# A depthwise convolution on TensorE: its band matrices and output banks held row by row instead of column by column

## The chip, the core and the metric

The kernel runs on one core of one Trainium2 chip. The metric is device time in microseconds (us) of one execution; lower is better. Times from a profile are those of one profiled execution.

## The reference, cut to what matters

```python
# x: (32, 384, 56, 56) fp32
def _gn(v, G=32, eps=1e-5):            # group norm, 12 channels a group, no affine part
    g = v.reshape(B, G, C // G, H, W)
    m = mean(g, (2, 3, 4)); s = var(g, (2, 3, 4))
    return ((g - m) / sqrt(s + eps)).reshape(v.shape)

v = _gn(x)                              # every dwconv is depthwise (one filter a channel)
out = dwconv(v, w77, 3, 3) + dwconv(v, w53, 2, 1) + dwconv(v, w35, 1, 2) \
    + dwconv(dwconv(v, w7w, 0, 3), w7h, 3, 0) + dwconv(dwconv(v, w5w, 0, 2), w5h, 2, 0) + bias
return x + out
```

All five convolutions together are one 7x7 depthwise convolution with zero padding of 3; the kernel adds the filters up once and convolves once.

## The kernel before, in words

**Layout.** The 128 partitions are 32 images times 4 quarters of an image (Q = 4, 14 rows of output each). A quarter with its 3 halo rows above and below is a slot of 20 rows by 56 columns (`IR` = 20, `SLOT`). A group of the norm has 12 channels (`CG`), loaded in three chunks of four (`CHUNK` = 4, `NCH` = 3) into `xin`, a ring of three groups (`XRING`). Loads run 8 chunks ahead (`AHEAD`).

**The convolution as matmuls.** The 56 columns are cut into 9 tiles of 6 columns (`TW`, `NT`) and a rest of 2 columns. For a channel, the normalised tile (20 rows x 6 columns = 120 values a partition, in `z`) is transposed on TensorE (`transpose`, L773, nine of them with fp32 data, and L770 for the rest) into PSUM `tps`. ScalarE copies it out as fp16 `xT` (`high`, L519), VectorE makes the fp16 remainder `xL` (`low`, L658). In `convolve` (L787) a transposed tile is the stationary operand, and the moving operand is a piece of a band matrix: 122 partitions (120 inputs and two rows for the bias), and for each an output block of 12 columns x 14 rows (`OW` = 12, `ROWS` = 14) that holds the filter taps at the right places and zeros elsewhere. Its products pile up in the PSUM bank `cps[:, h]` of one half of the image (h = 0: 27 columns from tiles 0 to 3; h = 1: 35 columns from tiles 4 to 8 and the rest). Each tile is multiplied three times: `xT` with the filter's fp16 high part and with its low part (L800, one after the other for the same tile), and `xL` with the high part (L811). So one channel has 8 + 4 matmuls in half 0, and 10 + 1 (the rest, L804) + 5 in half 1.

**Layout of bands and banks.** Before, a band piece is laid out column by column: `band` is `[P, NCH, OW, CHUNK, 2, IR]`, so the moving operand is read as 9 to 12 runs of 14 fp16 values, and a run lies 160 values after the one before. The bank is `(w r)`: all 14 rows of a column stand together, so every matmul writes one contiguous piece of the bank. At the image's edge, tile 0 writes 9 columns and tile 8 writes 11.

**Out of the banks.** VectorE adds half 0 to `xin` in place (`first_half`, L665, signals `first_done`); ScalarE copies half 1 to `y` (`second_half`, L525, `y_ready`), and GpSimd adds `y` to `xin` (L486, `sum_done`). The bank is read through `c_half`, with a step of 14 elements.

**What sets the order.** Each engine's instruction stream is written out by hand. For channel i of group g: TensorE transposes channel i + 2, then convolves channel i; VectorE does `first_half(i)`, some `statistics` (bn_stats pieces, L630, of groups g + 1 and g + 2, by the list `upto`), then `low(i + 2)`; ScalarE does `second_half(i)`, `normalise(i + 4)` (L512), `high(i + 3)`; GpSimd does its part of the normalisation of channel i + 4 (L414), the sum (L486), and the padding rows (`pads`, L406). At fixed channels of a group (`LATE` = 2, `SPREAD_AT` = 4, `VAR_AT` = 4, `ROOT_AT` = 4, `RECIP_AT` = 5, `SCALE_AT` = 5, all one later in group 0 by `late`) the statistics of the next group are aggregated, spread over partitions by a small matmul (L819) and turned into a scale and a shift.

**DMA.** Nearly all transfers are issued by SyncE (SP), in one in-order queue. For chunk k of group g (`steps`, L334) it waits until TensorE has finished the chunk (`half_done[1]`) and issues `load_band` for the next group (L291); waits for `sum_done` and stores the chunk in four DMAs (L308); waits for an earlier store and loads x for eight chunks on, in four DMAs (L318); then issues `load_bias` (L296) and `load_rest` (L301). All three band transfers of a chunk raise `band_loaded[k]`; TensorE waits for it at a chunk's first channel (L838).

**Where bands come from.** The setup (L674 to L704, VectorE) makes for each channel the summed filter as fp16 high and low parts in `strip`; GpSimd copies taps to `rstrip` (L388), ScalarE fills `bstrip` with the bias (L561). ScalarE's queue saves all three to DRAM (L545 to L565), and SP waits for the saves (`wait_saved`) before x chunk 6 and then loads the first group's bands (L324 to L330). A band load reads the DRAM strip for each of its 120 partitions from another start, so that the zero-padded taps come out shifted.

Of the kernel before, what the change touches and what calls it, by code (L numbers as in the profile page):

```python
# [5 lines left out]
def bass_groupnorm_dwconv_kernel(nc: bass.Bass, x, w77, b77, w53, b53, w35, b35, w7w, w7h, w5w, w5h, out):  # L6
# [20 lines left out]
    TW = 6  # L27
# [10 lines left out]
    CONST_AT = 96  # L38

# [12 lines left out]
    TAIL = (TW - 1) * LINE + IR - 1  # L52
# [3 lines left out]
    WIDTHS = [c1 - c0 for c0, c1 in HALVES]  # L56
    BANK = 512
# [9 lines left out]
    LATE = 2  # L67

    BANDS_AT = 6

    N_SMALL = 8
    N_EARLY = 16
# [4 lines left out]
    SPREAD_AT = 4  # L77
    VAR_AT = 4
    ROOT_AT = 4
    RECIP_AT = 5  # L80
    SCALE_AT = 5
# [16 lines left out]
    with ctx:  # L98
# [7 lines left out]
        with ExitStack() as early:  # L106
# [19 lines left out]
            strip = sb_early("strip", [NB, OW, CHUNK, 2, IR], fp16)  # L126
            rstrip = sb_early("rstrip", [NB, 3, REST, RW, CHUNK, IR], fp16)
            bstrip = sb_early("bstrip", [NB, 2, OW, CHUNK, 2, IR], fp16)
        band = sb("band", [P, NCH, OW, CHUNK, 2, IR], fp16)
        rband = sb("rband", [P, NCH, RW, CHUNK, IR], fp16)  # L130
# [127 lines left out]

        def c_half(h):

            return cps[:, h, 0:ROWS * WIDTHS[h]].rearrange("p (w r) -> p r w", r=ROWS)
# [49 lines left out]
        def _(sp):  # L311
# [8 lines left out]

            for dst, src, n in small[N_SMALL:]:
# [47 lines left out]
        def _(pool):  # L369
# [15 lines left out]
            for part, kind in enumerate((0, 1, 0)):  # L385
                for w in range(REST):
                    taps = strip[:, OW - TAPS + PAD - w:, :, kind, IR - TAPS:]
                    filled = nc.gpsimd.tensor_copy(rstrip[:, part, w, 0:TAPS - PAD + w, :, IR - TAPS:], taps)  # L388
# [83 lines left out]
            def steps(g):  # L472
                late = 1 if g == 0 else 0
                for i in range(CG):
# [15 lines left out]
                    if i - late == SCALE_AT and not last_group(g):  # L490
# [12 lines left out]
        def _(act):  # L503
# [24 lines left out]
            for dst, src, n in small[:N_SMALL]:  # L528
# [15 lines left out]
            act.wait_ge(strip_ready, 1)  # L544
            act.dma_start(bass.AP(taps_strip.tensor, 0, [[RECORD, NB], [1, RECORD]]),  # L545
                          strip[:, :, :, :, :]).then_inc(strip_saved, 16)

            act.dma_start(bass.AP(taps_strip.tensor, NB * RECORD, [[LINE, 1], [1, TAIL]]),
# [323 lines left out]
```

## Time and profile before

| | us |
|---|---|
| median of 3 runs | 1270.35 (1260.5 to 1273.53) |
| the profiled execution | 1273.32 |
| its span in the profile | 1271.5 |
| TensorE matmul busy | 1194.0 (94%) |
| TensorE weight load busy | 1180.1 (93%) |
| VectorE busy | 1129.2 (89%) |
| GpSimd busy | 1042.2 (82%) |
| ScalarE busy | 1037.6 (82%) |

All five rows are above 80%, so busy shares alone don't say what bounds the kernel. TensorE's matmuls are pipelined: the duration of one (some 240 ns) overlaps with those behind it, and what counts is the distance between starts.

### The profile page before, as it was taken

What the parts mean: (1) busy time and instruction counts of PE and PEld (TensorE: products, weight loads), DVE (VectorE), ACT (ScalarE), POOL (GpSimd) and SP (SyncE); (2) the same over time, 40 slices, a digit from 0 to 9 for tenths busy, and PEclk for the clock granted to TensorE, in tenths of its full rate; (3) what the DMA queues carried; (4) which work ended last, traced back from release to release, by engine and by line L of the source; (5) the groups of instructions that cost most, each with busy time, mean ns of one, the idle gap of its engine ahead of it and who ended that gap; (6) DMA issues with size and microseconds to landing.
All of it is one profiled execution on the core that took longest, in us unless ns stands there. A gap on an engine that the chain in (4) does not pass through costs nothing.

```text
span 1271.5 us, 37631 instructions
## 1 busy us (share of the span) xinstructions
PE 1194.0 (94%) x14656; PEld 1180.1 (93%) x14656; DVE 1129.2 (89%) x1726; ACT 1037.6 (82%) x1195; POOL 1042.2 (82%) x1463
## 2 busy tenths in 40 slices
PE   0699999999999999999999999999999999999998
PEld 0699999999999999999999999999999999999997
DVE  6689999999999989898989889898989998989965
ACT  2578888888888888888888888888888888888886
POOL 5578888888888888888888888888888888888885
PEclk9899999999999999999999999999999999999999
DMA  9989999999999999999999999999999999999653
GB/s 356 293 299 347 348 359 344 351 355 347 353 340 338 332 334 336 335 334 333 340 342 329 330 337 339 335 334 329 347 329 343 341 340 334 332 337 337 255 203 153
DMA packets 137667, 416.40 MB, mean 327 GB/s; under 512 B 15347, under 2 KB 27092, under 8 KB 137492
## 3 DMA queue, kind: packets, MB, share of 16 engines
q1 hardware_dynamic: 135952, 412.07, 89.9%
q8 instruction: 117, 1.92, 0.6%
q10 hardware_dynamic: 1540, 1.93, 0.4%
q14 instruction: 58, 0.48, 0.1%
HBM read 258.24 MB, written 155.71 MB: 326 GB/s over the span
## 4 chain that ended last, share of the span: by engine, by line
PE 33%; DMA 33%; SPq 26%; DVE 5%; issue 2%; ACTq 0%; ACT 0%; POOL 0%; POOLq 0%
DMA rband<-rest_strip 30%; PE cps L800 16%; SPq L308 15%; PE tps L773 9%; SPq L318 8%; PE cps L811 7%; DVE xL L658 2%; DVE bns L630 2%; SPq L291 1%; SPq L296 1%; DMA xin<-in_x_dram 1%; DMA bias_strip<-bstrip 1%; DVE xin L665 1%; DMA bia<-in_L_conv_b_dram 1%; PE tps L770 1%
## 5 line engine op out<-in xcount | busy, mean ns | idle before, releaser
L800 PE MATMUL cps<-band,xT 122*128 122x168 f16 (+2 forms) x6912 | 642.8, 238 | 32.5 <-DMA rband<-rest_strip 31.9
L486 POOL TENSOR_TENSOR xin<-xin,y 128x490 f32<-128x490 f32 x383 | 436.9, 1141 | 167.6 <-ACT y L525 159.4
L800 PEld LDWEIGHTS cps<-band,xT 122*128 122x128 f16 x6912 | 524.0, 98 | 44.8 <-DMA rband<-rest_strip 44.4
L658 DVE TENSOR_TENSOR xL<-tps,xT 120x1152 f16<-120x1152 f32 x384 | 515.3, 1342 | 6.8 <-ACT xT L519 6.8
L519 ACT ACTIVATE xT<-tps 120x1280 f16<-120x1280 f32 x384 | 469.9, 1224 | 13.4 <-PE tps L770 13.1
L773 PE MATMUL tps<-ident,z 128*120 128x128 f32 x3456 | 443.1, 274 | 8.2 <-ACT z L512 4.9
L630 DVE BATCH_NORM_STATS2 bns<-xin 128x6 f32<-128x448 f32 x672 | 388.8, 614 | 49.1 <-DMA xin<-in_x_dram 48.7
L525 ACT ACTIVATE y<-cps,chan 128x490 f32<-128x490 f32 x383 | 256.7, 670 | 185.5 <-PE cps L811 185.5
L773 PEld LDWEIGHTS tps<-ident,z 128*120 128x120 f32 x3456 | 374.5, 138 | 9.3 <-ACT z L512 7.1
L512 ACT ACTIVATE z<-xin,norm 128x720 f32<-128x720 f32 x384 | 377.1, 982 | 0.4 <-PE tps L770 0.3
L811 PE MATMUL cps<-band,xL 122*128 122x168 f16 (+2 forms) x3456 | 368.5, 233 | 0.0
L665 DVE SCALAR_TENSOR_TENSOR xin<-cps,chan,xin 128x378 f32<-128x378 f32 x384 | 233.3, 608 | 52.9 <-PE cps L811 32.3
L414 POOL TENSOR_SCALAR z<-xin,norm 128x360 f32<-128x360 f32 x384 | 246.8, 643 | 14.9 <-PE tps L770 8.6
L811 PEld LDWEIGHTS cps<-band,xL 122*128 122x128 f16 x3456 | 255.2, 99 | 0.0
L406 POOL TENSOR_SCALAR xin<-xin,inside,norm 128x672 f32<-128x672 f32 x191 | 172.4, 903 | 0.2
L770 PE MATMUL tps<-ident,zr 128*120 128x128 f16 x384 | 84.4, 220 | 0.3 <-POOL zr L435 0.3
L804 PE MATMUL cps<-rband,xT 120*128 120x70 f16 x384 | 77.1, 201 | 0.0
L424 POOL TENSOR_SCALAR zf<-xin,norm 128x160 f32<-128x160 f32 x96 | 60.3, 628 | 0.0
L429 POOL CAST zr<-zf 128x320 f16<-128x320 f32 x96 | 43.2, 450 | 13.2 <-POOL zf L424 0.8
L770 PEld LDWEIGHTS tps<-ident,zr 128*120 128x120 f16 x384 | 51.5, 134 | 0.6 <-POOL zr L435 0.6
L435 POOL TENSOR_TENSOR zr<-zf,zr 128x160 f16<-128x160 f32 x96 | 47.1, 491 | 0.1
L819 PE MATMUL cps<-spread,same 128*128 128x12 f32 x64 | 10.6, 240 | 30.5 <-DVE spread L638 30.5
(73 smaller groups left out, 185.8 us busy)
## 6 DMA issues: line engine op xcount, KB each, us to landing
out_dram<-xin SPq DMA_DIRECT2D x380, 392.0 KB, 5.5
xin<-in_x_dram SPq DMA_DIRECT2D x192, 560.0 KB, 6.7
xin<-in_x_dram SPq DMA_DIRECT2D x192, 476.0 KB, 8.0
band<-taps_strip SPq DMA_DIRECT2D x96, 450.0 KB
rband<-rest_strip SPq DMA_DIRECT2D x96, 93.8 KB
band<-bias_strip SPq DMA_DIRECT2D x96, 7.5 KB
out_dram<-xin SPq DMA_DIRECT2D x4, 196.0 KB, 2.3
bias_strip<-bstrip ACTq DMA_DIRECT2D x1, 720.0 KB, 9.2
```

Source lines behind the costliest of these rows:

```text
L308: eng.dma_start(dst, xin[q::Q, g % XRING, k * CHUNK + i0:k * CHUNK + i1, HALO:HALO + PIX]).then_inc(x_stored[k], 16)
L414: nc.gpsimd.tensor_scalar(z_tiles(n, NT_ACT, NT), x_tiles(g % XRING, i, NT_ACT, NT), norm[:, g % XRING, 0:1], norm[:, g % XRING, 1:2], ALU ...
L486: nc.gpsimd.tensor_tensor(xs, xs, y[:, i % 2, :].rearrange("p (r w) -> p r w", w=WIDTHS[1]), ALU.add).then_inc(sum_done, 1)
L512: nc.scalar.activation(z_tiles(n, 0, NT_ACT), x_tiles(g % XRING, i, 0, NT_ACT), ACT.Identity, bias=norm[:, g % XRING, 1:2], scale=norm[:, ...
L519: nc.scalar.activation(xT[0:KP, i % 3, :], tps[0:KP, i % 2, 0:(NT + 1) * P], ACT.Copy).then_inc(hi_ready, 1)
L525: nc.scalar.activation(y[:, i % 2, :].rearrange("p (r w) -> p r w", w=WIDTHS[1]), c_half(1), ACT.Identity, scale=chan[:, n:n + 1]).then_in ...
L630: return nc.vector.bn_stats(bns[:, s, :], xin[:, g % XRING, k * CHUNK:(k + 1) * CHUNK, at:at + STAT])
L658: nc.vector.tensor_tensor(xL[0:KP, i % 3, :], tps[0:KP, i % 2, 0:NT * P], xT[0:KP, i % 3, 0:NT * P], ALU.subtract).then_inc(lo_ready, 1)
L665: nc.vector.scalar_tensor_tensor(out=xs, in0=c_half(0), scalar=chan[:, n:n + 1], in1=xs, op0=ALU.mult, op1=ALU.add).then_inc(first_done, 1)
L773: nc.tensor.transpose(tps[0:KP, i % 2, t * P:(t + 1) * P], z[:, i % 2, t * KP:(t + 1) * KP], ident[:, :])
L800: nc.tensor.matmul(dst[:, col:col + cols, :], xT[0:KB, i % 3, t * P:(t + 1) * P], mats[part][:, off:off + cols, :], start=(t, part) == (sp ...
L811: last = nc.tensor.matmul(dst[:, col:col + cols, :], xL[0:KB, i % 3, t * P:(t + 1) * P], mats[0][:, off:off + cols, :], start=False, stop= ...
```

## The change

- `strip`, `band`, `bstrip` and `rstrip`, `rband` are laid out row by row: `band` is `[P, NCH, ROWS, CHUNK, 2, OW]`, and a moving operand is 14 runs of 12 fp16 values. `rband` has one more column (6 in place of 5).
- The banks are laid out row by row, with one column more a half (`PITCHES` = 28 and 36), so that each piece starts at an even column and is an even number of columns wide: tile 0 writes 10 columns in place of 9, tile 8 writes 12 in place of 11. A matmul writes 14 runs of 12 fp32 values, one bank row apart.
- `convolve` goes over a half's tiles in three passes: `xT` with all high parts, `xT` with all low parts, `xL` with the high parts.
- A band transfer is three DMAs: 96 partitions of the inner 16 input rows (2688 bytes each), and for the two rows at either edge 12 partitions each, of which after the first group only two output rows are loaded (384 bytes each); the zeros that stand there from the first group stay. So five DMAs a chunk raise `band_loaded` (`N_BAND`).
- SP issues bias and rest with the band, ahead of the store.
- The saves move from ScalarE's queue to SP's, behind the first three x chunks; the first group's bands are loaded one chunk each before x chunks 4, 5 and 6.
- Five of the ten weight loads are on each queue (before: two on SP's, eight on ScalarE's).
- 20 transposes of the identity (`N_AWAKE`) are put on TensorE before the first real one.
- `late` is gone: every group has `LATE` = 3, `SPREAD_AT` = `VAR_AT` = `ROOT_AT` = 5, `RECIP_AT` = `SCALE_AT` = 6, and `N_EARLY` is 14 instead of 16. VectorE waits for the saves before its first statistics of group 1, not behind them.

```diff
-    LINE = CHUNK * 2 * IR
-    RLINE = CHUNK * IR
-    RECORD = OW * LINE
-    RUN = OW * LINE
-    RWINDOW = RW * RLINE
-    RRECORD = 3 * REST * RWINDOW
+    LINE = CHUNK * 2 * OW
+    RLINE = CHUNK * (RW + 1)
+    RECORD = IR * LINE
+    RUN = ROWS * LINE
+    RRECORD = 3 * REST * IR * RLINE
+    RRUN = ROWS * RLINE
...
+    PITCHES = [w + 1 for w in WIDTHS]
+    LEFT = (0, 1)
...
-    LATE = 2
-
-    BANDS_AT = 6
-
-    N_SMALL = 8
-    N_EARLY = 16
+    LATE = 3
+
+    SAVES_AT = NCH
+    BANDS_AT = {NCH + 1: 0, NCH + 2: 1, NCH + 3: 2}
+    N_AWAKE = 20
+
+    N_SMALL = 5
+    N_EARLY = 2 * PER
...
+        def c_rows(h):
+
+            return cps[:, h, 0:ROWS * PITCHES[h]].rearrange("p (r w) -> p r w", w=PITCHES[h])
+
         def c_half(h):
-
-            return cps[:, h, 0:ROWS * WIDTHS[h]].rearrange("p (w r) -> p r w", r=ROWS)
+            return c_rows(h)[:, :, LEFT[h]:LEFT[h] + WIDTHS[h]]
...
+        def load_rows(eng, g, k, r0, r1, o0, o1):
+
+            dst = band[r0 * TW:r1 * TW, k, o0:o1, :, :, :].rearrange("p r c a w -> p (r c a w)")
+            eng.dma_start(dst, bass.AP(taps_strip.tensor, (g * NCH + k) * RECORD + (r0 + o0) * LINE,
+                                      [[LINE, r1 - r0], [1, TW], [1, (o1 - o0) * LINE]])).then_inc(band_loaded[k], 16)
+
         def load_band(eng, g, k):
-            dst = band[0:KP, k, :, :, :, :].rearrange("p r c a w -> p (r c a w)")
-            eng.dma_start(dst, bass.AP(taps_strip.tensor, (g * NCH + k) * RECORD,
-                                      [[1, IR], [LINE, TW], [1, RUN]])).then_inc(band_loaded[k], 16)
+
+            load_rows(eng, g, k, EDGE, IR - EDGE, 0, ROWS)
+            if g == 0:
+                load_rows(eng, g, k, 0, EDGE, 0, ROWS)
+                load_rows(eng, g, k, IR - EDGE, IR, 0, ROWS)
+            else:
+
+                load_rows(eng, g, k, 0, EDGE, ROWS - EDGE, ROWS)
+                load_rows(eng, g, k, IR - EDGE, IR, 0, EDGE)
...
             dst = rband[0:KR, k, :, :, :].rearrange("p r c w -> p (r c w)")
             eng.dma_start(dst, bass.AP(rest_strip.tensor, (g * NCH + k) * RRECORD,
-                                      [[RWINDOW, 3 * REST], [1, IR], [1, RWINDOW]])).then_inc(band_loaded[k], 16)
+                                      [[RLINE, KR], [1, RRUN]])).then_inc(band_loaded[k], 16)
...
             for e in range(AHEAD):
-                if e == BANDS_AT:
-                    wait_saved(sp)
-                    sp.dma_start(chan[:, :], bass.AP(chan_dram.tensor, 0, [[0, P], [1, C]])).then_inc(chan_loaded, 16)
-                    for k in range(NCH):
-                        load_band(sp, 0, k)
-                        load_bias(sp, 0, k)
-                        load_rest(sp, 0, k)
+                if e == SAVES_AT:
+                    save()
+                if e in BANDS_AT:
+                    k = BANDS_AT[e]
+                    if k == 0:
+                        wait_saved(sp)
+                        sp.dma_start(chan[:, :], bass.AP(chan_dram.tensor, 0, [[0, P], [1, C]])).then_inc(chan_loaded, 16)
+                    load_band(sp, 0, k)
+                    load_bias(sp, 0, k)
+                    load_rest(sp, 0, k)
                 wait_zeroed(sp, e)
                 load(e // NCH, e // NCH, e % NCH)
...
                     if not last_group(g):
                         wait(sp, half_done[1], g * CG + (k + 1) * CHUNK)
                         load_band(sp, g + 1, k)
+                        load_bias(sp, g + 1, k)
+                        load_rest(sp, g + 1, k)
...
                         load(g2, g2 % XRING, k2)
-                    if not last_group(g):
-                        load_bias(sp, g + 1, k)
-                        load_rest(sp, g + 1, k)
...
             for t in range(NT):
                 h = 0 if t < NT_FIRST else 1
                 reach = W - (t + 1) * TW - PAD
-                a, b = max(reach, 0), min(reach + OW, W)
-                spans[h].append((t, a - HALVES[h][0], b - a, a - reach))
+
+                col = reach - HALVES[h][0] + LEFT[h]
+                spans[h].append((t, col, min(OW, PITCHES[h] - col)))
...
-                    dst = cps[:, h, 0:ROWS * WIDTHS[h]].rearrange("p (w r) -> p w r", r=ROWS)
-                    for t, col, cols, off in spans[h]:
-                        for part in range(2):
-                            nc.tensor.matmul(dst[:, col:col + cols, :], xT[0:KB, i % 3, t * P:(t + 1) * P],
-                                             mats[part][:, off:off + cols, :], start=(t, part) == (spans[h][0][0], 0), stop=False,
+                    dst = c_rows(h)
+                    for part in range(2):
+                        for t, col, cols in spans[h]:
+                            nc.tensor.matmul(dst[:, :, col:col + cols], xT[0:KB, i % 3, t * P:(t + 1) * P],
+                                             mats[part][:, :, 0:cols], start=(t, part) == (spans[h][0][0], 0), stop=False,
                                              skip_group_check=True)
...
             share_triples(0, True).then_inc(quad_ready, 1)
+            for t in range(N_AWAKE):
+
+                nc.tensor.transpose(tps[:, 1, 0:P], ident[:, :], ident[:, :])
             transpose(0, 0)
```

## Rows read from the trace of the kernel before

**Rows 1.** Busy by stage: window, us, each engine's busy us, TensorE clock, DMA share, GB/s
```profile
20.00:30.00 10.00, 0.00 (x0) 0.00 (x0) 9.96 (x20) 1.23 (x4) 3.46 (x3) 1.00 1.03 409
100.00:385.00 285.00, 284.60 (x3547) 284.43 (x3546) 270.63 (x411) 249.13 (x287) 248.65 (x350) 1.00 0.95 349
424.00:1200.00 776.00, 750.69 (x9230) 739.51 (x9229) 702.55 (x1068) 647.84 (x745) 646.45 (x907) 1.00 0.94 335
```

**Rows 2.** A wait of TensorE, 424 to 1200 us: us in total, times, longest
```profile
PE cps L800 <- DMA rband<-rest_strip: 24.7, 53, 1.2
```

**Rows 3.** SP's queue in order of time, around 250 and at 540 us
```profile
250.23 0.80 SPq L291 DMA_DIRECT2D band<-taps_strip  x1
252.21 3.27 SPq L308 DMA_DIRECT2D out_dram<-xin  x4
255.53 3.15 SPq L318 DMA_DIRECT2D xin<-in_x_dram  x4
258.72 0.60 SPq L296 DMA_DIRECT2D band<-bias_strip  x1
259.37 0.79 SPq L301 DMA_DIRECT2D rband<-rest_strip  x1
...
539.79 2.49 SPq L291 DMA_DIRECT2D band<-taps_strip  x1
```

**Rows 4.** TensorE in order of time, one channel: start, us from first start to last end
```profile
534.86 1.15 PE L773 MATMUL tps<-ident,z 128*120 128x128 f32 x9
535.84 0.22 PE L770 MATMUL tps<-ident,zr 128*120 128x128 f16 x1
535.89 0.74 PE L800 MATMUL cps<-band,xT 122*128 122x126 f16 x8
536.48 0.44 PE L811 MATMUL cps<-band,xL 122*128 122x126 f16 x4
536.75 0.92 PE L800 MATMUL cps<-band,xT 122*128 122x168 f16 x10
537.50 0.20 PE L804 MATMUL cps<-rband,xT 120*128 120x70 f16 x1
537.54 0.52 PE L811 MATMUL cps<-band,xL 122*128 122x168 f16 x5
537.90 1.15 PE L773 MATMUL tps<-ident,z 128*120 128x128 f32 x9
```

**Rows 5.** Groups of instructions by shape: busy us, mean ns of one, idle before
```profile
L800 PE MATMUL cps<-band,xT 122*128 122x168 f16 x5376 | 542.0, 241 | 0.0
L811 PE MATMUL cps<-band,xL 122*128 122x168 f16 x2688 | 321.5, 236 | 0.0
```

**Rows 6.** DMA issues (KB each, us to landing): the page
```profile
out_dram<-xin SPq DMA_DIRECT2D x380, 392.0 KB, 5.5
xin<-in_x_dram SPq DMA_DIRECT2D x192, 560.0 KB, 6.7
xin<-in_x_dram SPq DMA_DIRECT2D x192, 476.0 KB, 8.0
band<-taps_strip SPq DMA_DIRECT2D x96, 450.0 KB
rband<-rest_strip SPq DMA_DIRECT2D x96, 93.8 KB
```

**Rows 7.** The start, all engines in order of time
```profile
11.92 0.36 DVE L675 TENSOR_TENSOR outer<-k7h,k7w 96x196 f32<-96x196 f32 x1 [8.30 <-DMA bia<-in_L_conv_b_dram]
18.23 11.15 DVE L630 BATCH_NORM_STATS2 bns<-xin 128x6 f32<-128x448 f32 x21
35.98 2.17 PE L773 MATMUL tps<-ident,z 128*120 128x128 f32 x9 [4.92 <-ACT z L512]
46.60 1.23 PE L800 MATMUL cps<-band,xT 122*128 122x126 f16 x8 [6.72 <-DMA rband<-rest_strip]
47.62 0.73 PE L811 MATMUL cps<-band,xL 122*128 122x126 f16 x4
```

More of the change, by code:

```diff
@@ L38, in bass_groupnorm_dwconv_kernel @@
     CONST_AT = 96
+    EDGE = 2
+    N_BAND = 5
     NT_ACT = 6
@@ L125, in bass_groupnorm_dwconv_kernel @@
             chcol = sb_early("chcol", [NB, CHUNK], fp32)
[L126 to L130, printed above, removed]
+            strip = sb_early("strip", [NB, IR, CHUNK, 2, OW], fp16)
+            rstrip = sb_early("rstrip", [NB, 3, REST, IR, CHUNK, RW + 1], fp16)
+            bstrip = sb_early("bstrip", [NB, 2, ROWS, CHUNK, 2, OW], fp16)
+        band = sb("band", [P, NCH, ROWS, CHUNK, 2, OW], fp16)
+        rband = sb("rband", [P, NCH, ROWS, CHUNK, RW + 1], fp16)
         y = sb("y", [P, 2, ROWS * WIDTHS[1]], fp32)
@@ L489, in steps @@
                         rest_low(g2, i2 // CHUNK)
-                    if i - late == SCALE_AT and not last_group(g):
+                    if i == SCALE_AT and not last_group(g):
                         pool.wait_ge(recip_ready, g + 2)
@@ L593, in steps @@
                     if not last_group(g):
-                        if i - late == ROOT_AT:
+                        if i == ROOT_AT:
                             standard_deviation(g + 1)
@@ L696, in _ @@
             dve.wait_ge(strip_zeroed, 1)
-            hi, lo = [strip[:, OW - TAPS:, :, part, IR - TAPS:].rearrange("p b c a -> p c a b") for part in range(2)]
+            hi, lo = [strip[:, IR - TAPS:, :, part, OW - TAPS:].rearrange("p a c b -> p c a b") for part in range(2)]
             scaled = kabs[:, :, :].rearrange("p c (a b) -> p c a b", b=TAPS)
@@ L724, in steps @@
                 first = g == 0
-                late = 1 if first else 0
                 more = [g + d < GROUPS for d in range(3)]
@@ L734, in steps @@
                 for i in range(CG):
-                    if more[1] and i - late == SPREAD_AT:
+                    if more[1] and i == SPREAD_AT:
                         dve.wait_ge(half_done[0], g * CG + i + 1)
@@ L739, in steps @@
                     first_half(g, i)
-                    if more[1] and i - late == VAR_AT:
+                    if more[1] and i == VAR_AT:
                         variance(g + 1)
-                    if more[1] and i - late == RECIP_AT:
+                    if more[1] and i == RECIP_AT:
                         reciprocal(g + 1)
@@ L746, in steps @@
                             last = statistics(g + d, s)
-                    if more[1] and i - late == LATE:
+                    if more[1] and i == LATE:
                         last.then_inc(stat_step, 1)
@@ L783, in _ @@
                 reach = W - (t + 1) * TW - PAD
-                a, b = max(reach, 0), min(reach + OW, W)
-                spans[h].append((t, a - HALVES[h][0], b - a, a - reach))
+                col = reach - HALVES[h][0] + LEFT[h]
+                spans[h].append((t, col, min(OW, PITCHES[h] - col)))
             def convolve(g, i, share):
                 n = g * CG + i
-                mats = [band[0:KB, i // CHUNK, :, i % CHUNK, part, 0:ROWS] for part in range(2)]
-                rest = rband[0:KR, i // CHUNK, :, i % CHUNK, 0:ROWS]
+                mats = [band[0:KB, i // CHUNK, :, i % CHUNK, part, :] for part in range(2)]
+                rest = rband[0:KR, i // CHUNK, :, i % CHUNK, :]
                 pe.wait_ge(hi_ready, n + 1)
@@ L809, in convolve @@
                     pe.wait_ge(lo_ready, n + 1)
-                    for t, col, cols, off in spans[h]:
-                        last = nc.tensor.matmul(dst[:, col:col + cols, :], xL[0:KB, i % 3, t * P:(t + 1) * P],
-                                                mats[0][:, off:off + cols, :], start=False, stop=t == spans[h][-1][0],
+                    for t, col, cols in spans[h]:
+                        last = nc.tensor.matmul(dst[:, :, col:col + cols], xL[0:KB, i % 3, t * P:(t + 1) * P],
+                                                mats[0][:, :, 0:cols], start=False, stop=t == spans[h][-1][0],
                                                 skip_group_check=True)
@@ L837, in steps @@
                     if i % CHUNK == 0:
-                        pe.wait_ge(band_loaded[i // CHUNK], (g + 1) * 3 * 16)
-                    convolve(g, i, i - late == SPREAD_AT and not last_group(g))
+                        pe.wait_ge(band_loaded[i // CHUNK], (g + 1) * N_BAND * 16)
+                    convolve(g, i, i == SPREAD_AT and not last_group(g))
                     if there and not ahead:
```

62 lines of the change are left out of this document (30 added, 32 removed).

## The prediction, made before the changed kernel was run

> **What bounds the kernel now.** I read the busy time by stage first. From 100 to 385 us TensorE has no idle time (284.60 of 285.00 us busy); from 424 to 1200 us it stands idle for 25.3 of 776 us [rows 1]. The waits name the cause: 24.7 us in 53 waits of the convolution for the band transfers, whose last is `rband` [rows 2]. There are about 64 chunk starts in that stretch, so nearly every chunk starts late. The DMA engines are busy in both stretches (0.95 and 0.94), but they deliver 349 GB/s in the first and 335 in the second; loading alone, they reach 409 at a share of 1.03 [rows 1]. So the kernel begins bound by TensorE, uses up the lead of its 8-chunk prefetch by about 400 us, and is then bound by DMA. SP's queue shows the same: a band issue takes 0.80 us at 250 us and 2.49 us at 540 us, when the rings are full [rows 3]. What TensorE itself costs is in its order of time: one channel from transpose to transpose is 537.90 - 534.86 = 3.04 us [rows 4]. A group of 12 is 36.6 us, with the spreading matmul 36.8. VectorE is next: 270.63 of 285 us busy [rows 1], 95%, or 34.9 us a group.
>
> **The sum starts from the profiled execution**, 1273.3 us (span 1271.5 and 1.8 around it), which is 3 us above the median of the three runs. Since the late stretch, where runs can differ most, should go, I add no correction for that.
>
> **Part 1, three passes and wider pieces.** At 2.4 GHz (granted clock 1.00) 168 columns need 70 ns. Half 0's eight `xT` matmuls hold 1260 columns, 525 ns, and take 590 (536.48 - 535.89); its four `xL` matmuls hold 630, 262 ns, and take 270. Half 1: ten hold 1652, 688 ns, and take 750; five hold 826, 344 ns, and take 360 [rows 4]. So where one tile's high and low parts alternate, a matmul costs 7 ns over its columns, (65 + 62) / 18, and in the `xL` pass 2.7 ns, (8 + 16) / 9. The durations agree: 241 ns on average against 236, that is some 10 ns more for every second one, the low one [rows 5]. Either it is the repeated target, or the place of the low part's runs (28 bytes long, 40 bytes behind the high part's). The passes end the first; the second changes (24 bytes long, 24 behind). I take both costs as gone, 18 x 4.3 = 79 ns, and rival 2 keeps the second. The wider pieces add 14 columns for tile 0 and 14 for tile 8, three times each, and 14 for the rest: 98 columns, 41 ns. Net -38 ns a channel, x 384 = -14.6 us. The period becomes 3.01 us, a group 36.3.
>
> The unknown is the price of 14 short runs of 48 bytes in the bank, since every write in this trace is contiguous. From below: nothing, as the 12 separate runs of the read cost at most the 2.7 ns. From above: the 10 ns of the low part over its 12 runs are 0.8 ns a run; 28 matmuls of 14 runs at 0.8 are 314 ns a channel, +120 us. Less than nothing is excluded, since the array time is that of the columns. I take 0, the price of the read's runs, the nearest row; the first rival is the other end.
>
> The Trainium skill (SBUF — State Buffer, the section on the DMA port swizzle) says that SBUF is read in lines of 16 bytes and that each cross to another line pays; by that rule a low run of before, which reaches into three lines where a high run reaches into two, is what costs, the trace's 10 ns fit it, and the 24-byte runs would touch two lines either way. No row here separates it from the repeated target.
>
> VectorE's and ScalarE's reads of the banks now run along a row; both are hidden behind TensorE (ScalarE 249 of 285 us busy [rows 1]), so whatever they gain is worth 0.
>
> **Part 2, less band traffic.** Before, a chunk's bands are 450.0 + 93.8 KB [rows 6] and 7.5 for the bias: 551 KB. After: 96 x 2688 bytes, 2 x 12 x 384, 2 x 2688 and 120 x 672, together 345 KB. That is -206 KB on 93 chunks and some 150 on the first three, about -20 of 412 MB. A group needs 3 x (2072 of x + 1568 of stores + 345) KB = 12.24 MB, which in 36.3 us is 337 GB/s; before it was 12.87 MB in 36.8, 350. The supply lay at 349 while TensorE was fed and at 335 when it wasn't [rows 1]. So the demand falls from the upper to just over the lower; and 349 was supplied with the same mix of reads and writes. I take the stalls away: 25.3 us idle in 424 to 1200; each of 53 waits hides about 0.17 us more, since the last matmul before it drains (238 ns long, 72 apart), 9 us; and about 2 us outside: -36 us. What is late next is TensorE's own stream. If supply stays at 335 GB/s, a group takes 36.5, +0.2 x 31 = 6 us.
>
> The Trainium skill (DMA: Bandwidth & Descriptors, the section on why a DMA increments its semaphore by 16) says a DMA runs on the largest number of engines up to 16 that divides the outermost sizes of both sides: 10 for the old band load (20 and 120), 6 for the old rest, 16 and 15 for the new. By it the old bands load some engines by over 20% more than others and the new ones hardly do, which would make the supply higher still; the share of 0.94 while TensorE waits for DMA [rows 1, 2] agrees with uneven engines.
>
> **Part 3, SP's order.** The two new edge DMAs, priced as the bias issue at 0.5 to 0.6 us, bias (0.6) and rest (0.79) now stand between the band issue and the store [rows 3]: 0.80 + 1.1 + 0.6 + 0.79 = 3.3 us after the chunk's end, where the store could begin at 2.0. Stores and x loads behind it come 1.3 us later, once; the loads have 8 chunks of lead. The whole chunk is 3.3 + 3.3 + 3.15 = 9.8 us of SP against 12.1: cost 0. Without that cover (SP at its backlog prices) it would be a part of rival 3. The bands, on the other hand, are asked for before stores and loads.
>
> **Part 4, the start.** Now VectorE waits until 11.92 for the last weight, does 6 us of filter arithmetic and begins the statistics at 18.23, done at 29.38; transposes start at 35.98; the bands arrive only at 46.6 [rows 7]. After: three more weight loads on SP (0.45 us each) delay x by 1.3 us, but the last weight is issued by 3.2 us and, ahead of the x traffic, should land at about 6: filter done at 12. Statistics then follow x: a chunk is 2.12 MB, 5.2 us at 409 GB/s, so the third lands at about 22 and its 7 pieces (3.7 us of the 11.15) end at 25.7, -3.7 us. From there to a convolution that has its data are about 10.2 us as now (29.38 to 39.6: the 6.6 us to the first transpose, 2, 1.2 for `xT`), so 35.9. Saves (1.4 MB behind the third chunk) land at 26 to 27; the first bands, behind x chunk 3, at 33 to 34: not last. First matmul at about 36 in place of 46.6: -10.6. The 20 transposes keep the clock up: the first eight matmuls take 1.02 us (47.62 - 46.60) where they take 0.59 later [rows 4, 7], so the first channel is some 1.4 us shorter. Sum -12 us. From nothing gained but the half clock (-1) to -15 are the bounds.
>
> **Part 5, later steps and `late`.** The distance from aggregation to spreading and on stays, at one channel later; padding at channel 6 follows at once on the scale, as in group 0 now. VectorE's work per group is the same, 34.9 of 36.3 us: slack 1.4. I take 0, up to +0.3 us a group, 9 us.
>
> **Sum:** 1273.3 - 14.6 - 36 - 12 = 1210.7, so 1211 us.
>
> **Rivals.**
> 1. *Short bank runs cost.* 392 run starts a channel at 0.8 ns: 3.01 + 0.31 = 3.32 us, 1211 + 120 = 1331. It is slower than before from 63 us / (384 x 392) = 0.42 ns a run. For: no row has such writes. Against: they stay on even columns, whole pairs of fp32, and the read's runs cost nearly nothing. The Trainium skill (PSUM — Partial Sum Buffer, Specifications) says that the bank has 8-byte lines and that any access that isn't contiguous slows matmuls significantly; taken literally that is this rival. Chance 0.16.
> 2. *The low part stays dear* (it starts 8 bytes off 16): 9 matmuls x 14 runs x 0.8 = 0.10 us a channel, +39: 1250. For: no row tells place and repeat apart. Against: the runs are shorter and sit otherwise. 0.11.
> 3. *DMA still bounds*, because of tiny edge packets or x loads with stores: half of the stalls stay, +18: 1229; all of them, 1247. 0.15.
> 4. *VectorE becomes the bound* and the start gives half: +9 + 6: 1226. 0.08.
>
> **How the numbers follow.** Forecast 0.50, range of its own 1197 to 1224. Faster by over 1% (below 1257.6; about what a measurement of this kernel tells from no change): forecast and rivals 2 to 4, with a tenth of them lost to combinations, 0.79. Slower takes rival 1 but for its small prices: 0.15. Within 1%: 0.06. The range of 1190 to 1262 leaves out rival 1 and little below.
>
> **What would show it.** TensorE busy throughout from 80 us on, a channel every 3.01 us; no wait for bands after the first; SP waiting for TensorE at each chunk; high and low matmuls equally long; first matmul at 36 us; DMA at 335 to 340 GB/s. A channel of over 3.1 us with TensorE never idle would prove me wrong on the runs; waits for `rband` or for x, on DMA; a wait for `xL` or the halves, on VectorE.

## The result, and the profile after

| | before | after |
|---|---|---|
| median of 20 runs each, us | 1270.57 (1260.4 to 1278.76) | 1260.08 (1259.03 to 1261.12) |
| span of the profiled execution, us | 1271.5 | 1258.2 |

The ratio is 0.992, with a 95% interval of 0.990 to 0.994: 0.8% faster, where 5% was forecast. The same views as before, of the changed kernel. First the busy time by stage, to be held against [rows 1]:

```profile
100.00:385.00 285.00, 276.71 (x3450) 273.53 (x3448) 264.30 (x401) 243.42 (x279) 240.79 (x341) 1.00 0.89 325
424.00:1200.00 776.00, 754.16 (x9394) 745.60 (x9392) 720.27 (x1087) 664.86 (x759) 656.61 (x921) 1.00 0.88 320
```

The change of character stands in one comparison. Before, TensorE was never idle early and idle for 3.3% late. Now it is idle for about the same share in both stages: 8.3 of 285 us (2.9%) and 21.8 of 776 us (2.8%). The DMA share fell from 0.94 to 0.88. A loss that is the same from 100 us on isn't a supply that runs dry; it belongs to each group. The waits of TensorE between 424 and 1200 us name it (columns as in [rows 2]):

```profile
PE tps L792 <- POOL zr L476: 13.1, 20, 0.9
PE tps L795 <- DVE xL L681: 8.8, 21, 0.4
```

The band wait of [rows 2], 24.7 us, is gone from this view. Over the whole span one is left, 1.2 us at the first chunk. In its place are two waits with 20 and 21 occurrences in 776 us, that is one each in every group. Both are waits of the transposes for another compute engine: one for `xL`, the fp16 remainder that VectorE makes, and one for `zr`, the normalised rest columns, which GpSimd makes once for each chunk of four channels. The page has the two large band transfers, answering to [rows 6]:

```profile
band<-taps_strip SPq DMA_DIRECT2D x96, 252.0 KB
...
rband<-rest_strip SPq DMA_DIRECT2D x96, 78.8 KB
```

TensorE in order of time, answering to [rows 4], first one channel as it usually is, then the two places in the same group where it waits:

```profile
536.28 1.15 PE L795 MATMUL tps<-ident,z 128*120 128x128 f32 x9
537.26 0.22 PE L792 MATMUL tps<-ident,zr 128*120 128x128 f16 x1
537.32 0.72 PE L823 MATMUL cps<-band,xT 122*128 122x140 f16 x8
537.88 0.44 PE L834 MATMUL cps<-band,xL 122*128 122x140 f16 x4
538.16 0.89 PE L823 MATMUL cps<-band,xT 122*128 122x168 f16 x10
538.89 0.20 PE L827 MATMUL cps<-rband,xT 120*128 120x84 f16 x1
538.93 0.53 PE L834 MATMUL cps<-band,xL 122*128 122x168 f16 x5
539.29 1.15 PE L795 MATMUL tps<-ident,z 128*120 128x128 f32 x9
...
551.00 0.53 PE L834 MATMUL cps<-band,xL 122*128 122x168 f16 x5
551.94 1.17 PE L795 MATMUL tps<-ident,z 128*120 128x128 f32 x9 [0.41 <-DVE xL L681]
...
569.01 0.27 PE L792 MATMUL tps<-ident,zr 128*120 128x128 f16 x1 [0.64 <-POOL zr L476]
...
574.12 1.15 PE L795 MATMUL tps<-ident,z 128*120 128x128 f32 x9
```

The usual channel takes 539.29 - 536.28 = 3.01 us, as forecast. The group, from 536.28 to 574.12, takes 37.84 us, 1.5 more than the 36.3 forecast. In the usual channel the transposes start 0.36 us after the last pass; at 551.94 they start 0.94 after it, so this wait costs 0.58 us, more than the 0.41 in the bracket, because the last matmul drains meanwhile.

Why VectorE is late at 551.94 can be read in its own order of time, channel 3 of that group:

```profile
547.42 0.61 DVE L688 SCALAR_TENSOR_TENSOR xin<-cps,chan,xin 128x378 f32<-128x378 f32 x1 [0.62 <-PE cps L834]
547.95 1.15 DVE L653 BATCH_NORM_STATS2 bns<-xin 128x6 f32<-128x448 f32 x2
549.14 0.72 DVE L658 BATCH_NORM_AGGREGATE triple<-bns 128x2 f32<-128x126 f32 x1
...
549.89 0.63 DVE L661 TENSOR_TENSOR spread<-quarter,triple 128x12 f32<-128x12 f32 x1
550.45 1.34 DVE L681 TENSOR_TENSOR xL<-tps,xT 120x1152 f16<-120x1152 f32 x1
551.72 0.59 DVE L688 SCALAR_TENSOR_TENSOR xin<-cps,chan,xin 128x378 f32<-128x378 f32 x1
```

From one `first_half` to the next VectorE needs 551.72 - 547.42 = 4.30 us, in a channel that TensorE does in 3.02. The same channel of the kernel before (there channel 2):

```profile
209.27 0.61 DVE L665 SCALAR_TENSOR_TENSOR xin<-cps,chan,xin 128x378 f32<-128x378 f32 x1
209.79 0.62 DVE L630 BATCH_NORM_STATS2 bns<-xin 128x6 f32<-128x448 f32 x1
210.46 0.72 DVE L635 BATCH_NORM_AGGREGATE triple<-bns 128x2 f32<-128x126 f32 x1
...
211.21 0.17 DVE L638 TENSOR_TENSOR spread<-quarter,triple 128x12 f32<-128x12 f32 x1
211.30 1.35 DVE L658 TENSOR_TENSOR xL<-tps,xT 120x1152 f16<-120x1152 f32 x1
212.56 0.60 DVE L665 SCALAR_TENSOR_TENSOR xin<-cps,chan,xin 128x378 f32<-128x378 f32 x1
```

That is 3.29 us. The new one has a second statistics piece beside the aggregation (the list `upto` steps from 5 to 7 in channel 3), +0.53 us, and the 12-element operation of `spread` (it prepares the small matmul that spreads the statistics) takes 0.63 us instead of 0.17. GpSimd's order of time shows what it waits for, and also the cause of the second wait:

```profile
549.37 1.13 POOL L526 TENSOR_TENSOR xin<-xin,y 128x490 f32<-128x490 f32 x1 [0.35 <-ACT y L565]
...
561.59 0.26 POOL L493 TENSOR_SCALAR norm<-norm,mv 128x1 f32<-128x1 f32 x1
561.95 0.90 POOL L447 TENSOR_SCALAR xin<-xin,inside,norm 128x672 f32<-128x672 f32 x1
...
564.56 0.90 POOL L447 TENSOR_SCALAR xin<-xin,inside,norm 128x672 f32<-128x672 f32 x1
...
567.36 1.16 POOL L526 TENSOR_TENSOR xin<-xin,y 128x490 f32<-128x490 f32 x1
568.47 0.49 POOL L476 TENSOR_TENSOR zr<-zf,zr 128x160 f16<-128x160 f32 x1
```

`spread` runs from 549.89 to 550.52, and ends as GpSimd's sum does (549.37 + 1.13 = 550.50). The same holds all through the trace: in 30 of the 32 groups `spread` starts while GpSimd's sum runs, takes 0.63 to 0.64 us and ends 25 to 30 ns behind the sum; the other two take 0.17. In the second place GpSimd goes without a gap from the last step of scale and shift (561.59) through sums, two padding operations and parts of the normalisation to `zr` (568.96): scale and first padding row stand in one channel now, where before they had a channel each, and `zr`, which TensorE wants for the first channel of the next group, is the work at the end of that queue. It ends at 568.96, and the transpose that waits for it starts at 569.01.

The Trainium skill (SBUF — State Buffer, "Who interferes with whom") says that a VectorE instruction with two SBUF inputs contends with a GpSimd instruction that reads SBUF, and that the one issued first has the port until it ends. The trace agrees: `spread` has two SBUF inputs and lasts until the sum is over, while `xL`, with one input in PSUM, takes its 1.34 us beside any GpSimd work (1.33 to 1.36 us in all groups).

### The profile page after: what moved, and what is told of

It reads as the page before. It is cut to its first block, busy times and chain, and to the rows that moved or that the text cites. A ratio compares the mean times of both kernels' runs of the same rounds, so it can differ in the third digit from the quotient of the medians.

```text
span 1258.2 us, 37862 instructions
## 1 busy us (share of the span) xinstructions
PE 1183.2 (94%) x14676; PEld 1168.1 (93%) x14676; DVE 1138.9 (91%) x1726; ACT 1044.6 (83%) x1195; POOL 1040.8 (83%) x1463
## 4 chain that ended last, share of the span: by engine, by line
PE 68%; DVE 11%; POOL 8%; issue 5%; ACT 4%; DMA 2%; SPq 1%; ACTq 0%; POOLq 0%
PE cps L823 28%; PE tps L795 23%; PE cps L834 14%; DVE xL L681 3%; POOL xin L526 3%; DVE bns L653 3%; ACT xT L559 3%; POOL xin L447 2%; PE tps L792 2%; DVE triple L658 2%; ACT y L565 2%; POOL z L455 2%; DVE xin L688 1%; DVE spread L661 1%; POOL zr L476 1%
## 5 line engine op out<-in xcount | busy, mean ns | idle before, releaser
L823 PE MATMUL cps<-band,xT 122*128 122x168 f16 (+1 forms) x6912 | 618.9, 234 | 1.2 <-DMA rband<-rest_strip 1.2
L823 PEld LDWEIGHTS cps<-band,xT 122*128 122x128 f16 x6912 | 505.6, 97 | 1.9 <-DMA rband<-rest_strip 1.4
L834 PE MATMUL cps<-band,xL 122*128 122x168 f16 (+1 forms) x3456 | 372.9, 234 | 1.4 <-DVE xL L681 1.4
L827 PE MATMUL cps<-rband,xT 120*128 120x84 f16 x384 | 80.3, 209 | 0.0
L827 PEld LDWEIGHTS cps<-rband,xT 120*128 120x128 f16 x384 | 37.2, 97 | 0.0
```

The costliest lines, as they stand in the source:

```text
L823: nc.tensor.matmul(dst[:, :, col:col + cols], xT[0:KB, i % 3, t * P:(t + 1) * P], mats[part][:, :, 0:cols], start=(t, part) == (spans[h][0 ...
L834: last = nc.tensor.matmul(dst[:, :, col:col + cols], xL[0:KB, i % 3, t * P:(t + 1) * P], mats[0][:, :, 0:cols], start=False, stop=t == spa ...
```

## The experiments

The theory was that the later steps of the normalisation (Part 5 of the prediction) cost some 1.45 us a group, 44 us in all, and that the layout, the passes and the lighter band loads brought what they were forecast to bring. The rival was that these parts themselves brought less, and the two waits were only where the loss showed. The measured times are medians, of 4 runs where no number is given, and a ratio compares with runs of the kernel before that were made beside them; the medians of those lay between 1269.4 and 1274.3 us.

**e1: the changed kernel with the steps where they were.**

```diff
-    LATE = 3
+    LATE = 2
-    N_EARLY = 2 * PER
+    N_EARLY = 16
-    SPREAD_AT = 5        (VAR_AT, ROOT_AT the same)
+    SPREAD_AT = 4
-    RECIP_AT = 6         (SCALE_AT the same)
+    RECIP_AT = 5
...
+                late = 1 if g == 0 else 0
-                    if i == SCALE_AT and not last_group(g):
+                    if i - late == SCALE_AT and not last_group(g):
```

> The changed kernel with the old steps of the statistics (LATE 2, SPREAD, VAR and ROOT 4, RECIP and SCALE 5, N_EARLY 16, all one later in group 0). Theory A (the later steps cost what is lost: one of two statistics pieces too many beside the aggregate at channel 3, and scale and first padding in one channel of GpSimd): a group takes 36.4 us in place of 37.8, no wait for zr, 31 x 1.4 = 43 us less, 1260 to about 1217. Theory B (a channel of 3.02 us leaves VectorE and GpSimd no slack, whatever the steps): the waits move by a channel but stay, 1250 to 1260. Theory C (DMA can't feed a faster stream): waits for rband or x come back, 1230 to 1245.

Measured: 1216.29 us (1215.67 to 1217.3), ratio 0.955 (0.949 to 0.960). By stage:

```profile
100.00:385.00 285.00, 285.00 (x3591) 285.00 (x3589) 273.15 (x414) 252.31 (x291) 251.49 (x354) 1.00 0.93 338
424.00:1200.00 776.00, 776.00 (x9770) 776.00 (x9768) 729.09 (x1096) 686.53 (x790) 682.86 (x956) 1.00 0.88 322
```

TensorE is not idle for a moment in either stage, and a group takes 36.4 us. The later steps cost 1260.1 - 1216.3 = 43.8 us, nearly all that the forecast missed. VectorE works more here than in the changed kernel (729 against 720 us of 776) and holds nobody up, so it isn't its total that made TensorE wait.

**e2: one statistics piece moved from channel 3 to channel 2.**

```diff
-                    upto = [2, 4, 5, 7, 8, 9, 11, 13, 15, 17, 19, 21]
+                    upto = [2, 4, 6, 7, 8, 9, 11, 13, 15, 17, 19, 21]
```

> The changed kernel with one piece of statistics at channel 3 and two at channel 2 (upto 2, 4, 6, 7 in place of 2, 4, 5, 7). Theory A: of the 1.5 us a group that are lost, the wait for xL before the transposes of channel 5 (0.65 us) goes, the wait for zr (0.9 us) stays: -0.5 to -0.65 us a group, about 1242. Theory B: VectorE as a whole is too slow, moving a piece changes nothing: 1260.

Measured: 1240.96 us, ratio 0.974 (0.968 to 0.980). `spread` over the whole span, by shape, in the changed kernel and then in this one:

```profile
L661 DVE TENSOR_TENSOR spread<-quarter,triple 128x12 f32<-128x12 f32 x32 | 19.4, 605 | 1.1
```

```profile
L661 DVE TENSOR_TENSOR spread<-quarter,triple 128x12 f32<-128x12 f32 x32 | 5.5, 171 | 1.1
```

One number in a list is worth 19.1 us. The piece itself is only moved; but with it out of the way `spread` can start 0.53 us earlier, ahead of GpSimd's sum (541.27 and 541.28 us in one group of e2), and takes 171 ns on average in place of 605. The period of channel 5, from the end of one channel's work on TensorE to the next one's, falls from 3.8 to 3.2 us, of which 0.18 is the matmul of the spread; that of channel 10 stays at 3.9. How the gain divides between the piece and the shorter `spread` wasn't tried apart.

**e10: GpSimd's padding of the first chunk made short.** It leaves out part of the work: in chunk 0 only 6 of the 168 halo values a channel are corrected, so the output there is another one.

```diff
-                rows = xin[:, g % XRING, k * CHUNK:(k + 1) * CHUNK, at:at + HALO]
+                rows = xin[:, g % XRING, k * CHUNK:(k + 1) * CHUNK, at:at + (HALO if k else 2 * PAD)]
```

> The changed kernel as it is, later steps and all, but GpSimd's two padding operations for a group's first chunk (channels 6 and 7) cover 6 of their 168 values a channel: the rest of those halo rows is left as it was. That takes some 0.7 us from GpSimd in channel 6 and in channel 7. If the scale and the first padding in one channel make GpSimd late for the rest's tile, the wait for zr goes and only the wait for xL stays: -0.8 us a group, 1260 to 1235. If the wait comes from the scale's own chain (the square root at channel 5), it stays: 1260.

Measured: 1233.37 us, ratio 0.969 (0.962 to 0.976). Of the two waits in 424 to 1200 us one is left:

```profile
PE tps L795 <- DVE xL L681: 8.7, 21, 0.4
```

The wait for `zr` is gone and channel 10 takes 3.03 us; channel 5 still takes 3.8. That is 26.7 us. With the 19.1 of e2 the two places make 45.8 us, against 43.8 for both undone together (e1). Counted in the traces, over the 30 groups behind group 0, it is 18.1 + 25.9 = 44.0 against 43.4 us. The two waits are separate, and between them they are the whole loss.

**e5: the reverse, the kernel before with the later steps** (the constants of e1 the other way round, `late` gone).

> The kernel before with the later steps alone (LATE 3, SPREAD, VAR and ROOT 5, RECIP and SCALE 6, N_EARLY 14 in every group). Theory A: while TensorE is fed (100 to 385 us) a group takes 38.0 to 38.3 us in place of 36.8, with waits for zr and xL; that uses as much as the DMA supply allows (38.5 us a group), so the rest changes little: about 1275 to 1285. Theory B (only the shorter channel of the changed kernel makes them late): nothing changes, 1270.

Measured: 1275.19 us (10 runs), ratio 1.005 (1.002 to 1.008). The waits of TensorE from 424 to 1200 us:

```profile
PE tps L767 <- POOL zr L435: 12.0, 21, 0.9
PE tps L770 <- DVE xL L656: 7.5, 20, 0.4
```

The same two waits appear in the old layout, so they come from the steps and not from the new bands. Yet the time rises by only 5 us. A group takes 38.1 us from start to end, and at that pace the DMA engines keep up and the band waits disappear: one wait replaces the other. The same edit costs 5 us where DMA bounds the kernel late and 44 where it doesn't.

**e3: the kernel before with the three passes alone.**

```diff
-                    for t, col, cols, off in spans[h]:
-                        for part in range(2):
+                    for part in range(2):
+                        for t, col, cols, off in spans[h]:
```

> The kernel before with the three passes alone, everything else as it was. If the repeated target is what makes the low part's matmul 9 ns longer, high and low are both at 72 to 73 ns from start to start and a channel falls from 3.05 to about 2.97 us. If it is where the low part's 28-byte runs start, low stays at 81 ns and the channel at 3.05. Time: the DMA-bound stretch hides either, so 1265 to 1272.

Measured: 1269.27 us (10 runs), ratio 0.998 (0.993 to 1.003), no difference clear of the spread (1254.29 to 1277.75). The profiled execution took 1277.75 us; its `xT` matmuls by shape, to be held against [rows 5]:

```profile
L800 PE MATMUL cps<-band,xT 122*128 122x168 f16 x5376 | 598.9, 243 | 0.0
```

They take 243 ns, not shorter than the 241 of before. Now that high and low parts stand apart, they can be told apart: from start to start a matmul of the high part takes 72 ns and one of the low part 85. While TensorE is fed, a channel takes 3.07 us, neither the 2.97 nor the 3.05 that was expected: in the old layout the passes make it 0.02 us longer.

**e4: the changed kernel with the parts alternating again**, the same edit the other way.

> The changed kernel with high and low parts of one tile alternating again. If the repeated target costs, the low matmul takes 81 ns in place of 72.5, a channel +0.08 us, and the time +15 to +30 us (1275 to 1290). If the place of the runs cost it, nothing changes: 1260.

Measured: 1259.47 us against 1260.08, and

```profile
L823 PE MATMUL cps<-band,xT 122*128 122x168 f16 x6144 | 569.7, 235 | 0.0
```

They take 235 ns on average, and 72.5 ns from start to start for high and low alike. So a target written twice in a row costs nothing here, and the passes bring nothing. What cost before was where the low part's runs lay: 28 bytes that begin 8 bytes off a multiple of 16. In the new layout a low run begins 8 off as well, but is 24 bytes long and ends on a multiple of 16.

The Trainium skill (SBUF — State Buffer, Specifications) gives lines of 16 bytes and a price for each cross to another line. By it an old low run reaches into three lines and an old high run, like both new ones, into two, and the trace agrees: 85, 72, 72.5 and 72.5 ns. Here the extra line cost 13 ns in a matmul of 12 runs, about 1.1 ns a run.

**e9: the rest's rows set on multiples of 16 bytes** (e1 with 8 values a channel in place of 6). In e1 a channel's run of 12 bytes starts at 0, 12, 24 or 36 within a row of 48, so that those of channels 1 and 2 of a chunk reach over a multiple of 16.

```diff
-    RLINE = CHUNK * (RW + 1)
+    RLINE = CHUNK * (RW + 3)
```

> The changed kernel with the old steps (1216), and the rest's rows padded from 6 to 8 values, so that each run of 6 starts on a multiple of 16 bytes. If runs that reach over a 16-byte edge are what costs, the rest and the matmul behind it lose 7 ns each in channels 1 and 2 of a chunk: 192 x 14 ns = 2.7 us, 1213.5. If not, 1216; the rest's transfer grows by a third (26 KB a chunk) and should stay hidden.

Measured: 1215.17 us (1214.41 to 1215.99) against 1216.29 for e1. The rest's matmuls by shape, in e1 and then here:

```profile
L830 PE MATMUL cps<-rband,xT 120*128 120x84 f16 x384 | 80.4, 209 | 0.0
```

```profile
L830 PE MATMUL cps<-rband,xT 120*128 120x84 f16 x384 | 77.7, 202 | 0.0
```

The mean falls from 209 to 202 ns. Rest and next matmul together are 14 ns shorter, from start to start, in channels 1 and 2 of a chunk and unchanged in 0 and 3: on average 7 ns a channel, 2.7 us in 384. The 30 groups behind group 0 are 2.5 us shorter in the trace; the profiled spans differ by 1.9 us, the medians by 1.1, which is near the spread of either. This is the fastest version found, 0.957 (0.953 to 0.962) of before, though its lead over e1 is small.

**e6: the kernel before, band load of even shares.** The same bytes in two DMAs, of 16 and of 4 input rows.

```diff
-            eng.dma_start(dst, bass.AP(taps_strip.tensor, (g * NCH + k) * RECORD,
-                                      [[1, IR], [LINE, TW], [1, RUN]])).then_inc(band_loaded[k], 16)
+            for r0, r1 in ((0, 16), (16, IR)):
...
+                                          [[1, r1 - r0], [LINE, TW], [1, RUN]])).then_inc(band_loaded[k], 16)
```

> The kernel before with the band load cut into 16 and 4 of its 20 rows: the same bytes, one DMA more a chunk, so that four fifths of the band go over all 16 engines. If uneven engines make the DMA-bound stretch, the group there falls from 38.5 to 37.0 us or less and the time to 1240 to 1250. If bytes do, nothing changes: 1270. Between, both do.

Measured: 1252.36 us (1242.79 to 1259.59), ratio 0.986 (0.979 to 0.994). The late stage, and the band wait:

```profile
424.00:1200.00 776.00, 764.41 (x9449) 757.62 (x9447) 717.94 (x1090) 664.47 (x764) 663.50 (x931) 1.00 0.96 337
```

```profile
PE cps L801 <- DMA rband<-rest_strip: 9.0, 17, 1.3
```

The wait for bands falls from 24.7 us in 53 to 9.0 in 17 (beside it stand four waits for `xL`, 1.6 us). Groups stay at 36.8 us until about 610 us, where before the lead was used up by about 400, and then take up to 39. At equal bytes the median is 19 us below that of before in the same series (1271.84), by the interval between 8 and 27: about half of what Part 2 gained. The run changes the shares of the engines and makes two DMAs of one, so it shows that the form of the load counts, and that it is the evenness is argued. The form wasn't the only way either: e7 shows that fewer bytes alone gain the whole.

The Trainium skill (DMA: Bandwidth & Descriptors, "Why a DMA increments its semaphore by 16 and not by 1") gives 10 engines for a load of 20 by 120 and 16 for one of 16 by 96, as the prediction told. The run agrees in direction, with fewer waits at the same bytes and a late DMA share of 0.96 in place of 0.94; no view here lists the engines of a single DMA, so the 10 and the 16 are not shown.

**e7: e1 with the band loaded whole, all zeros included, in one DMA of 120 partitions.**

```diff
-            load_rows(eng, g, k, EDGE, IR - EDGE, 0, ROWS)
...
+            load_rows(eng, g, k, 0, IR, 0, ROWS)
```

> The changed kernel with the old steps (1216), and its band load as one DMA of all 120 partitions with all zeros: 53 KB more a chunk, two DMAs fewer, 10 engines in place of 16. If the evenness counts, TensorE waits for bands again in the later part, some 0.3 to 1 us a group: 1222 to 1240. If only the total of bytes does (12.4 MB a group, 341 GB/s, between the two supplies of before): 1216 to 1222.

Measured: 1216.8 us against 1216.29, and TensorE again without idle time:

```profile
424.00:1200.00 776.00, 776.00 (x9770) 776.00 (x9770) 728.91 (x1096) 686.88 (x789) 685.22 (x957) 1.00 0.91 326
```

With rows of 12 values in place of 20 the load is already small enough; leaving out the edge rows' zeros and cutting the load in three gain nothing on top.

**e8: e1 without the 20 transposes of the identity** (`N_AWAKE` = 0).

> The changed kernel with the old steps (1216), without the 20 transposes of the identity ahead of the first real one. If they keep the clock up, the first transposes and the first channel run at 1.2 GHz again: the first transposes 2.1 in place of 1.0 us, and the time +1 to +3 us (1217 to 1219). If TensorE's clock rises in time anyway, since data come late, nothing changes: 1216.

Measured: 1217.42 us (6 runs, 1216.04 to 1219.37) against 1216.29 (4 runs, 1215.67 to 1217.3): a microsecond at most, within the spread. Its start in order of time:

```profile
33.19 2.17 PE L798 MATMUL tps<-ident,z 128*120 128x128 f32 x9 [4.92 <-ACT z L553]
...
37.28 1.18 PE L826 MATMUL cps<-band,xT 122*128 122x140 f16 x8
...
39.27 0.45 PE L837 MATMUL cps<-band,xL 122*128 122x140 f16 x4 [0.81 <-DVE xL L683]
```

Transposes and first matmuls are slower (2.17 and 1.18 us, with the transposes 1.50 and 0.73 in the changed kernel), but TensorE then waits 0.81 us for `xL` in place of 1.39. And the transposes don't secure the clock for long. In e1, which has them, the first matmuls are as fast, at a granted clock of 1.00 from 37.2 to 38.2 us, but it is 0.50 (1.2 GHz) from 38.9 to 41.7, behind waits of TensorE of 2.02 us for the bands and 0.92 for `xL`:

```profile
38.92 0.72 PE L837 MATMUL cps<-band,xL 122*128 122x140 f16 x4 [0.92 <-DVE xL L683]
39.43 1.61 PE L826 MATMUL cps<-band,xT 122*128 122x168 f16 x10
```

The ten take 0.89 us without the 20 transposes. What was saved ahead of the waits was given back behind them. In the changed kernel's own trace the clock held, so what the transposes are worth there wasn't measured.

## Why the prediction was wrong, and where it was right

| step | forecast, us | measured, us |
|---|---|---|
| Part 1, passes and wider pieces | -14.6 | -12 |
| Part 2, band traffic | -36 | -37 |
| Part 3, SP's order | 0 | 0 |
| Part 4, the start | -12 | -8 |
| Part 5, later steps and `late` | 0, up to +9 | +43.5 |
| sum | -62.6 | -13.5 |

The spans differ by 13.3 us. Without Part 5 the sum of measured terms is -57, and e1, which is the change without Part 5, measured a span 56.0 us below that of before. The terms are read from the starts of the channels in the traces. The 30 groups behind group 0 take 1140.4 us before and 1092.2 in e1: 0.38 us a group is the shorter channel, and the remaining 37 us is what the groups of before take beyond their early pace of 36.8 us. The measured 1260 lies inside the widest range named, 1190 to 1262, but by none of the ways that the prediction had named.

**Part 5 is the step that failed.** It said "VectorE's work per group is the same, 34.9 of 36.3 us: slack 1.4. I take 0, up to +0.3 us a group, 9 us". The work per group was right. But TensorE's transposes may wait for `xL` of two channels earlier, so the cover is some two channels deep, not a group. What had to be added up was VectorE's and GpSimd's work channel by channel against 3.02 us: 3.29 + 0.53 = 3.82 us in channel 3 from the rows of before (4.30 measured), and GpSimd's unbroken row of work from channel 6 to 8. The list `upto` stands in the kernel and the durations in the trace of before, so both sums could have been made. The sum had no term for `spread` either, which takes 0.17 us or 0.63 by whether it starts ahead of GpSimd's sum or behind it (e2). And it read "as in group 0 now" as a sign that scale and padding may stand together. The trace of before has the price of that, in group 0:

```profile
85.03 0.27 PE L770 MATMUL tps<-ident,zr 128*120 128x128 f16 x1 [0.34 <-POOL zr L435]
```

There the first matmuls of two channels start at 81.35 and 85.13 us, 3.78 apart where 3.05 is usual. In group 0 such a delay comes once; at 30 times it is 22 us. The measured price of Part 5: 37.84 us a group against 36.4 (e1), 1.45 x 30 = 43.5 us; e2 and e10 divide it into some 18 and 26.

**Part 1** had the right sign and a size somewhat off: 3.05 to 3.02 us a channel, or 36.77 to 36.39 a group, x 32 = 12 us against 14.6. "Either it is the repeated target, or the place of the low part's runs": it was the place (e3, e4). The three passes, which the prediction took to end a cost of the repeated target, did nothing, and the gain came from the layout. The 2.5 us missing are the price of the rest's runs, which reach over a multiple of 16 bytes in two channels of four and had no term in the sum (e9, 2.5 to 2.8 us). The unknown, the price of short runs in the bank, was taken at 0 and is 0: 72.5 ns for 168 columns in 14 runs against 72 for a contiguous piece.

**Part 2** held in the time: the band waits went, the DMA share fell to 0.88 late and 0.89 early at 320 and 325 GB/s (the forecast of 335 to 340 was for the shorter groups; e1 has 338 early and 322 late), and in e1 TensorE's own stream is what comes next, as forecast. (The "about 64" chunk starts of the prediction are about 60, 776 us at 12.8 us a chunk; nothing hangs on it.) **Part 3** held as well: SP waits for TensorE before each chunk. **Part 4** named the right chain but for two links. The start of the changed kernel in order of time, TensorE and VectorE, answering to [rows 7]:

```profile
32.85 1.50 PE L795 MATMUL tps<-ident,z 128*120 128x128 f32 x9 [0.57 <-ACT z L552]
...
33.79 3.78 DVE L653 BATCH_NORM_STATS2 bns<-xin 128x6 f32<-128x448 f32 x7 [2.48 <-DMA xin<-in_x_dram]
...
36.76 0.73 PE L823 MATMUL cps<-band,xT 122*128 122x140 f16 x8 [1.21 <-DMA rband<-rest_strip]
...
38.89 0.45 PE L834 MATMUL cps<-band,xL 122*128 122x140 f16 x4 [1.39 <-DVE xL L681]
```

The first matmul comes at 36.76 us (forecast 36, [rows 7] 46.60), so 9.8 us earlier instead of 10.6. The bands were last there after all, by 1.2 us. The clock did its part in the matmuls (0.73 us for the first eight at a granted clock of 1.00; 1.23 in [rows 7], where it was 0.50), and a wait took it back: VectorE, busy until 33.79 + 3.78 = 37.57 us with statistics that had waited for x, delivers `xL` 1.39 us late. And from its first matmul to the first transposes of group 1, group 0 takes 45.2 us, 1.6 longer than before (43.6); what makes it so wasn't tried alone. That leaves 8 us.

**The rivals.** Rival 1 (short bank runs) and rival 2 (the low part stays dear) are refuted, by the 72.5 ns and by the equal 235 ns. Rival 3 (DMA still bounds) is refuted by e7, which has more to load and no wait. Rival 4 (VectorE becomes the bound) comes nearest: TensorE does wait for VectorE. But it was worked out as a shortage of VectorE's time, worth 9 us of its 15, and e1 has more VectorE work in the same window without any wait. The bound was not an engine's total but the order within a group, and the greater half of it was GpSimd's.

## What to carry to other kernels

Where an order is written out by hand, a step that is moved has to be placed in its slot: add up the engine's work in that channel and compare it with the depth of the buffers behind it, not with the slack of a whole group. A loss that repeats with the count of the groups, and is the same early and late, points to such a slot. And an edit that costs little in a kernel bound by DMA (e5, 5 us) has its price as soon as the DMA bound is lifted (44 us), so parts of a change that lift a bound and parts that lengthen the stream should be measured apart.

## What the hardware showed that was not expected

- A VectorE operation on 12 elements a partition took 171 ns when it started ahead of a GpSimd operation (e2), and in the changed kernel 629 to 641 ns when it started behind one, until 25 to 30 ns after that one's end (605 is the mean of all 32).
- A moving operand's runs of 28 bytes, 8 bytes off a multiple of 16, made a matmul of 12 runs 13 ns longer when such matmuls followed one another (e3), and some 9 ns when they alternated with aligned ones ([rows 4]: 590 + 750 ns for 2912 columns, where the pace of the `xL` passes, 630 ns for 1456, gives 1260; 80 ns in 9 pairs).
- Fourteen separate runs of 12 fp32 values in a PSUM bank, all from even columns, cost nothing measurable. The Trainium skill (PSUM — Partial Sum Buffer, Specifications) says that any access that isn't contiguous slows matmuls significantly; here the measurement decides against it, for runs of whole pairs. Runs from an odd column weren't tried.
- The band load cut into 16 and 4 input rows, at equal bytes, moved the point from which DMA bounds the kernel from about 400 to about 610 us (e6).
